# Global attention of a macaron block: one sigmoid instruction over two banks, and value products of four heads issued together

## The chip, the cores and the metric

The kernel runs on one core of one Trainium2 chip. A core has five engines with instruction queues of their own: TensorE (matrix products, written to the accumulation memory PSUM, which has eight banks of 512 fp32 columns on 128 partitions), ScalarE (activations such as the sigmoid), VectorE, GpSimd and SyncE (which issues transfers). The engines meet through semaphores: an instruction can wait until a semaphore has reached a value, and adds to one when it is done. The metric is the device time of one execution in microseconds; 3705.6 us is the median of three runs before (3697.82 to 3710.14).

## The reference, cut to what matters

The input is 4 batches of 512 tokens with 128 features. The block is: layer norm, half of a six-layer windowed-attention stack added, layer norm, a global attention added, layer norm, half of the same stack again. The change lies in the global attention, which has 16 heads of 8 features and a sigmoid in place of the softmax:

```python
scores = jnp.einsum('bhqd,bhkd->bhqk', q, k) * SCALE
w = jax.nn.sigmoid(scores)
w = w / (w.sum(axis=-1, keepdims=True) + EPS)
out = jnp.einsum('bhqk,bhkd->bhqd', w, v)
out = out.transpose(0, 2, 1, 3).reshape(B, S, H)
return jnp.einsum('bsh,oh->bso', out, Wo)
```

Each batch and head has a 512 x 512 matrix of scores, so 4 x 16 of these are made, put through the sigmoid and multiplied with the values.

## The kernel before, in words

The program is a row of blocks with a barrier of all engines between them: norm, stack, norm, global attention (`global_attention`, from line 1288), norm, stack, norm. Work of one block never runs beside work of the next.

Inside the global attention, each engine has its own instruction list, written out by hand. The 16 heads form 4 groups of 4 (`GROUPS`, `HPG`). The work on scores is cut into *units*: a unit is one batch, one group, one key tile of 128 keys (`t`), and one half `h` of the group, that is two heads, for all 512 queries. `unit(n)` gives these for unit number n; a batch has 32 units, the whole 128. `h` changes fastest, then the key tile, then the group.

For one unit TensorE does two things. `score(n)` (line 1344) makes two fp16 products of 128 x 512, one per head, into banks `ps[2h]` and `ps[2h+1]`: keys on the partitions, queries in the columns. It waits until the sigmoid of unit n-2, the last to read the same two banks, is done (semaphore `g_act_sig`). `apply(n)` (line 1354) multiplies the sigmoid's result with the values of the two heads: two fp32 products with a stationary operand of 128 x 32, the output on the 32 partitions of head i = 2h + j of the group, in bank `ps[4 + g % 2]`. Thus each product uses one of four column groups of TensorE's array, 32 columns wide. It adds up over the four key tiles. The value operand has a column of ones, so that the sum of the weights comes out with it. An fp32 product stands in the trace as two records. TensorE's list is: `score(n)`, then `apply(n-2)`, for n from 0 to 129, with some other products between.

ScalarE's list (line 1439) has for each unit two sigmoids of 128 x 512, each from one bank into one half of a buffer slot `sig[n % 4]`; there are four slots, and the slot is free when `apply(n-4)` is done (`g_pe_o`).

Between these lies the staging of the next batch: `project` (line 1324) makes queries and keys at the units of `STAGE_AT`, ScalarE makes an fp16 copy (`high`, line 1410), VectorE builds the score operands (`split`, line 1462); `value` makes the values. `collect` on ScalarE (line 1424) copies a finished group out of PSUM two units into the next group; `gather` and `output` on TensorE (lines 1367 and 1379) and `normalise` on VectorE divide by the sums and apply the output weights, a batch later.

Of the kernel before, what the change touches and what calls it, by code (L numbers as in the profile page):

```python
# [5 lines left out]
F32 = mybir.dt.float32  # L6
# [3 lines left out]
ACT = mybir.ActivationFunctionType  # L10
AX = mybir.AxisListType

P = 128
# [24 lines left out]
HPG = 4  # L38
# [41 lines left out]
def build(nc, x_in, gWq, gWk, gWv, gWo, Wqkv, q_scale, k_scale, Wo, ln_g, ln_b, W1, b1, W2, b2,  # L80
          rope_in, ident_in, mask_in, slot_in, sel_in, out):
    ctx = ExitStack()
    with ctx:
# [68 lines left out]
        gel = sb("gel", [P, 2, SEQ])  # L152
        hid = sb("hid", [P, 3, SEQ])

        ps = [ctx.enter_context(nc.psum_tensor(f"ps{i}", [P, 512], F32)) for i in range(4)]
        sv_all = ctx.enter_context(nc.psum_tensor("sv_all", [P, 1024], F32))
        ps += [sv_all[:, 0:512], sv_all[:, 512:1024]]
        ps += [ctx.enter_context(nc.psum_tensor(f"ps{i}", [P, 512], F32)) for i in range(6, 8)]
# [1129 lines left out]
        def global_attention():  # L1288
# [15 lines left out]
            def unit(n):  # L1304
                b, u = divmod(n, UNITS)
                return b, u // PER_GROUP, (u // 2) % TILES, u % 2

            with nc.Block() as block:
# [13 lines left out]
                @block.tensor  # L1322
                def _(pe):
                    def project(b, j):

                        g, k = divmod(j, 2)
                        i = 8 * b + j
                        if i >= 2:
                            pe.wait_ge(g_dve_st, i - 1)
                        if b >= 2 and j < 2:  # L1330
                            pe.wait_ge(g_dve_x, b - 1)
                        if b and j == 6:
                            pe.wait_ge(g_act_v, b + 1)
                        pe.matmul(ps[6 + k][:, :], gw_qk[:, k, g, :, :, :].rearrange("p i r d -> p (i r d)"),
                                  xs[:, b, :], start=True, stop=True).then_inc(g_pe_q, 1)

                    def value(b):
                        pe.wait_ge(g_dve_st, 8 * b + (5 if b else 7))
                        for t in range(TILES):
                            last = pe.matmul(ps[6][:, t * P:(t + 1) * P], xs[:, b, t * P:(t + 1) * P], gwT[:, 2, :],  # L1340
                                             start=True, stop=True)
                        last.then_inc(g_pe_v, 1)

                    def score(n):
                        b, g, t, h = unit(n)
                        pe.wait_ge(g_dve_st, 8 * b + 2 * g + 2)
                        if n >= 2:
                            pe.wait_ge(g_act_sig, n - 1)
                        for j in range(2):
                            i = 2 * h + j  # L1350
                            last = pe.matmul(ps[i][:, :], k_st[:, g, i, t * P:(t + 1) * P], q_st[:, g, :], start=True, stop=True)
                        last.then_inc(g_pe_s, 1)

                    def apply(n):
                        b, g, t, h = unit(n)
                        pe.wait_ge(g_act_v, b + 1)
                        pe.wait_ge(g_act_sig, n + 1)
                        if t == 0 and h == 0 and GROUPS * b + g >= 2:
                            pe.wait_ge(g_act_o, GROUPS * b + g - 1)
                        for j in range(2):  # L1360
                            i = 2 * h + j
                            last = pe.matmul(ps[4 + g % 2][32 * i:32 * i + 32, :], vaug[b % 2][:, t, HPG * g + i, :],
                                             sig[:, n % 4, j, :], start=t == 0, stop=t == TILES - 1,
                                             skip_group_check=True)
                        last.then_inc(g_pe_o, 1)

                    def gather(b):

                        pe.wait_ge(g_act_o, GROUPS * (b + 1))
                        pe.wait_ge(g_dve_st, 8 * min(b + 2, BATCHES))  # L1370
                        pe.wait_ge(g_act_v, min(b + 2, BATCHES))
                        if b:
                            pe.wait_ge(g_dve_x, b)
                        for k in (1, 0):
                            for g in range(GROUPS):
                                last = pe.matmul(ps[6 + k][:, :], sel[:, k, g, :], og[:, g, :], start=g == 0, stop=g == GROUPS - 1)
                            last.then_inc(g_pe_nd, 1)

                    def output(b):
                        pe.wait_ge(g_dve_r, 3 * (b + 1))  # L1380
                        pe.matmul(ps[6][:, :], gwT[:, 3, :], att, start=True, stop=True).then_inc(g_pe_wo, 1)

                    pe.wait_ge(g_zero, 2)
                    pe.wait_ge(g_act_w, 1)
                    for j in range(8):
                        project(0, j)
                    value(0)
                    total = UNITS * BATCHES
                    for n in range(total + 2):
                        if n < total:  # L1390
                            score(n)
                        if n >= 2:
                            apply(n - 2)
                        if n >= total:
                            continue
                        b, u = divmod(n, UNITS)
                        if b and u == ND_AT:
                            gather(b - 1)
                        if b and u == WO_AT:
                            output(b - 1)  # L1400
                        if b + 1 < BATCHES and u in STAGE_AT:
                            project(b + 1, STAGE_AT[u])
                        if b + 1 < BATCHES and u == V_AT:
                            value(b + 1)
                    gather(BATCHES - 1)
                    output(BATCHES - 1)

                @block.scalar
                def _(act):
# [29 lines left out]
                    for n in range(UNITS * BATCHES):  # L1439
                        b, g, t, h = unit(n)  # L1440
                        act.wait_ge(g_pe_s, n + 1)
                        if n >= 4:
                            act.wait_ge(g_pe_o, n - 3)
                        for j in range(2):
                            last = act.activation(sig[:, n % 4, j, :], ps[2 * h + j][:, :], ACT.Sigmoid, scale=GD ** -0.5)
                        last.then_inc(g_act_sig, 1)

                        u = n % UNITS
                        if n > 2 and u % PER_GROUP == 2:
                            collect(*divmod(n // PER_GROUP - 1, GROUPS))  # L1450
                        if u >= 1 and b + 1 < BATCHES:
                            if u - 1 in STAGE_AT:
                                high(b + 1, STAGE_AT[u - 1])
                            if u - 1 == V_AT:
                                value(b + 1)
                        if u == UNITS - 1 and b + 1 < BATCHES:
                            high(b + 1, STAGE_AT[u])
# [149 lines left out]
```

## Time and profile before

| what | us |
|---|---|
| median of three runs | 3705.6 |
| profiled execution, span (the page has no other time for it) | 3698.0 |
| TensorE busy | 3345.2 (90%) |
| VectorE busy | 2824.4 (76%) |
| GpSimd busy | 2338.6 (63%) |
| ScalarE busy | 2242.4 (61%) |

The engines are PE (TensorE's products), PEld (its loads of the stationary operand), ACT (ScalarE), DVE (VectorE), POOL (GpSimd) and SP (SyncE). Busy times are unions of the instructions' spans, shares are of the whole span, and a stage can have other limits than the whole. Ends of products are modelled, so starts are the safer numbers. In the names, `oT` is the memory in which the sigmoid's results `sig` lie, `sv_all` holds the banks 4 and 5 of the value products, `ps` the other banks, `w_stage` and `arena` hold the values of even and odd batches, `qT` the collected groups. A granted clock of 1.00 is 2.4 GHz for TensorE, 0.50 is 1.2 GHz.

### The profile page before, as it was taken

The numbers are of one execution on the slowest core, as the hardware profiler recorded it, in microseconds if no ns is written. First come the engines' busy times: TensorE is split into PE (matmuls) and PEld (weight loads), VectorE is DVE, ScalarE is ACT, GpSimd is POOL, SyncE is SP. The second block draws the span as 40 slices with busy tenths as digits, with TensorE's granted clock in tenths as the row PEclk, the third lists the DMA queues.
The fourth block names the chain that finished last, engine by engine and source line by source line (L and its number), as shares of the span: only waits on it lengthen the run. The fifth ranks groups of instructions, "written<-read, shape, count | busy, mean of one in ns | idle before, by whom it ended". The sixth has DMA issues, their size and how long they took to land. (4 is left out here: it accounts for less than half of the span.)

```text
span 3698.0 us, 147404 instructions
## 1 busy us (share of the span) xinstructions
PE 3345.2 (90%) x61692; PEld 2152.2 (58%) x61692; DVE 2824.4 (76%) x4178; ACT 2242.4 (61%) x4098; POOL 2338.6 (63%) x2167
## 2 busy tenths in 40 slices
PE   5899999999989999986998889999999999999997
PEld 2666666666666666663222566666666666666664
DVE  4888888888887888873232877878888888888883
ACT  3566766666665666652664555656666666566663
POOL 4777777776676787761000767667677767667762
PEclk8999999999999999997999999999999999999998
DMA  4334334333333333321000223333333323323321
GB/s 121 80 79 126 85 88 115 80 101 100 80 97 96 84 104 81 85 62 33 1 1 6 74 72 82 82 78 94 82 80 95 91 67 103 74 68 102 82 65 38
DMA packets 216860, 289.97 MB, mean 78 GB/s; under 512 B 61068, under 2 KB 105864, under 8 KB 215304
## 3 DMA queue, kind: packets, MB, share of 16 engines
q1 hardware_dynamic: 216200, 280.54, 29.4%
q8 instruction: 491, 8.04, 0.9%
q14 instruction: 169, 1.38, 0.1%
HBM read 43.43 MB, written 10.49 MB: 15 GB/s over the span
## 5 line engine op out<-in xcount | busy, mean ns | idle before, releaser
L1165 POOL TENSOR_TENSOR rot<-t 128x512 f32<-128x512 f32 x768 | 974.4, 1272 | 310.8 <-DVE t L1024 303.4
L1171 POOL TENSOR_TENSOR qkn<-rot,rn 128x512 f32<-128x512 f32 x768 | 792.1, 1042 | 180.8 <-DVE rn L1047 180.8
L1023 DVE TENSOR_TENSOR t<-ps,table 128x512 f32<-128x512 f32 x768 | 525.8, 685 | 155.2 <-ACT sq L853 148.7
L1177 POOL TENSOR_TENSOR prob<-prob,rsum 128x512 f32<-128x512 f32 x192 | 296.7, 1545 | 394.4 <-DVE rsum L1066 393.7
L1024 DVE TENSOR_TENSOR t<-ps,table 128x512 f32<-128x512 f32 x768 | 521.7, 679 | 0.0
L692 PE MATMUL sv_all<-pT,arena 64*64 64x32 f32 x24576 | 418.9, 221 | 85.4 <-issue 85.4
L624 PE MATMUL ps<-w_pair,in_hi 128*128 128x512 f16 x1152 | 450.1, 391 | 34.7 <-POOL in_lo L1192 15.7
L853 ACT ACTIVATE sq<-ps 128x512 f32<-128x512 f32 x768 | 443.3, 600 | 38.6 <-PE ps L626 36.8
L859 ACT ACTIVATE arena<-ps 128x512 f32<-128x512 f32 x384 | 226.5, 590 | 393.4 <-PE ps L626 390.2
L1030 DVE TENSOR_REDUCE n<-sq 128x16 f32<-128x1024 f32 x384 | 464.0, 1208 | 0.0
L692 PEld LDWEIGHTS sv_all<-pT,arena 64*64 64x64 f32 x24576 | 391.3, 136 | 124.5 <-issue 124.4
L648 PE MATMUL ps<-ident,qkn 128*128 128x128 f32 x3072 | 455.8, 279 | 5.9 <-issue 3.4
L625 PE MATMUL ps<-w_pair,in_hi 128*128 128x512 f16 x1152 | 447.5, 388 | 4.7 <-issue 4.7
L626 PE MATMUL ps<-w_pair,in_lo 128*128 128x512 f16 x1152 | 447.0, 388 | 3.5 <-issue 3.5
L648 PEld LDWEIGHTS ps<-ident,qkn 128*128 128x128 f32 x3072 | 369.5, 143 | 123.3 <-issue 39.5
L886 ACT ACTIVATE oT<-sv_all 128x512 f32<-128x512 f32 x384 | 208.4, 595 | 282.0 <-PE sv_all L692 282.0
L665 PE MATMUL sv_all<-kT,qT 64*32 64x64 f32 x24576 | 305.0, 228 | 75.0 <-issue 74.9
L706 PE MATMUL ps<-oT,wo_sb 128*128 128x256 f32 x1536 | 364.9, 381 | 0.7 <-issue 0.7
L665 PEld LDWEIGHTS sv_all<-kT,qT 64*32 64x32 f32 x24576 | 263.5, 106 | 168.4 <-issue 167.9
L879 ACT ACTIVATE pT<-ps 128x512 f32<-128x512 f32 x384 | 212.9, 596 | 225.3 <-PE ps L678 224.5
L1054 DVE TENSOR_REDUCE smax<-sv_all 128x16 f32<-128x1024 f32 x192 | 234.0, 1219 | 115.1 <-PE sv_all L665 114.8
L706 PEld LDWEIGHTS ps<-oT,wo_sb 128*128 128x128 f32 x1536 | 285.4, 191 | 47.2 <-issue 3.8
(125 smaller groups left out, 5100.3 us busy)
## 6 DMA issues: line engine op xcount, KB each, us to landing
arena<-arena SPq DMA_DIRECT2D x1152, 128.0 KB, 2.4
arena<-arena SPq DMA_DIRECT2D x768, 64.0 KB, 2.0
w_pair<-w_split SPq DMA_DIRECT2D x44, 256.0 KB, 4.6
w_stage<-in_L_ffn_Wqkv SPq DMA_DIRECT2D x6, 1536.0 KB, 8.5
w_split<-split SPq DMA_DIRECT2D x30, 256.0 KB, 2.5
wo_sb<-in_L_ffn_Wo SPq DMA_DIRECT2D x12, 512.0 KB, 4.3
xsh<-xs SPq DMA_DIRECT2D x48, 128.0 KB, 2.5
f_in<-xs SPq DMA_DIRECT2D x48, 128.0 KB, 2.2
```

What stands on the lines that cost most here:

```text
L624: pe.matmul(dst, in_hi[:, q, cols], wcols(w_hi), start=True, stop=False)
L625: pe.matmul(dst, in_hi[:, q, cols], wcols(w_lo), start=False, stop=False)
L626: return pe.matmul(dst, in_lo[:, q, cols], wcols(w_hi), start=False, stop=True)
L648: last = pe.transpose(tr[c % 2][:, i * P:(i + 1) * P], qkn[:, 0, c, i * P:(i + 1) * P], ident[:, :])
L665: last = pe.matmul(sv[par][w * WIN:(w + 1) * WIN, pair * KEYS:(pair + 1) * KEYS], qT[r, p, pair, w * WIN:(w + 1) * WIN], kT[r, p, pair, w ...
L692: last = pe.matmul(sv[half_of][par * DH:(par + 1) * DH, j * P + w * WIN:j * P + (w + 1) * WIN], vw[r, v, w, j * P + par * DH:j * P + (par ...
L706: last = pe.matmul(fa[:, 0:2 * P], wo_sb[:, c, :], oT[:, c, cols], start=c == 0, stop=c == PAIRS - 1)
L1023: dve.tensor_tensor(t1[:, b, :].rearrange("p (h d) -> p h d", d=DH), src, cos, ALU.mult)
L1024: dve.tensor_tensor(t2[:, b, :].rearrange("p (h k d) -> p h k d", k=2, d=hd), halves, sin, ALU.mult).then_inc(dve_rot, 1)
L1030: dve.tensor_reduce(n2[:, 2 * h:2 * h + 2, :], sq[:, 2 * h:2 * h + 2, :].rearrange("p c (h d) -> p (c h) d", d=DH), axis=AX.X, op=ALU.add) ...
L1165: pool.tensor_tensor(rot[:, c, :], t1[:, c % 2, :], t2[:, c % 2, :], ALU.add).then_inc(pool_add, 1)
L1171: pool.tensor_tensor(qkn[:, 0, c, :].rearrange("p (h d) -> p h d", d=DH), rot[:, c, :].rearrange("p (h d) -> p h d", d=DH), rn[:, c, :].un ...
```

## The change

Two things are changed, both in the global attention. First, banks 0 to 3 are now declared as two tensors `duo` of 1024 columns, two adjacent banks each, and ScalarE has one sigmoid of 128 x 1024 for a unit in place of two of 128 x 512. Second, TensorE issues `apply` only after every odd unit's scores, then for both units of a key tile at once: four value products on four column groups in a row. The order of TensorE's list becomes score(2m), score(2m+1), apply(2m-2 and 2m-1). `apply` waits for the sigmoids of both units, and adds to `g_pe_o` after the second and after the fourth product. Buffers and all other waits stay as they are. (The list of `ps` slices has the same banks as before.)

```diff
-        ps = [ctx.enter_context(nc.psum_tensor(f"ps{i}", [P, 512], F32)) for i in range(4)]
+        duo = [ctx.enter_context(nc.psum_tensor(f"duo{i}", [P, 1024], F32)) for i in range(2)]
+        ps = [duo[i // 2][:, 512 * (i % 2):512 * (i % 2 + 1)] for i in range(4)]
...
                     def apply(n):
-                        b, g, t, h = unit(n)
+
+                        b, g, t, _ = unit(n)
                         pe.wait_ge(g_act_v, b + 1)
-                        pe.wait_ge(g_act_sig, n + 1)
-                        if t == 0 and h == 0 and GROUPS * b + g >= 2:
+                        pe.wait_ge(g_act_sig, n + 2)
+                        if t == 0 and GROUPS * b + g >= 2:
                             pe.wait_ge(g_act_o, GROUPS * b + g - 1)
-                        for j in range(2):
-                            i = 2 * h + j
+                        for i in range(HPG):
                             last = pe.matmul(ps[4 + g % 2][32 * i:32 * i + 32, :], vaug[b % 2][:, t, HPG * g + i, :],
-                                             sig[:, n % 4, j, :], start=t == 0, stop=t == TILES - 1,
+                                             sig[:, (n + i // 2) % 4, i % 2, :], start=t == 0, stop=t == TILES - 1,
                                              skip_group_check=True)
-                        last.then_inc(g_pe_o, 1)
+                            if i % 2:
+                                last.then_inc(g_pe_o, 1)
...
-                        if n >= 2:
-                            apply(n - 2)
+                        if n >= 2 and n % 2:
+                            apply(n - 3)
...
-                        for j in range(2):
-                            last = act.activation(sig[:, n % 4, j, :], ps[2 * h + j][:, :], ACT.Sigmoid, scale=GD ** -0.5)
-                        last.then_inc(g_act_sig, 1)
+                        act.activation(sig[:, n % 4, :, :], duo[h][:, :].rearrange("p (j t) -> p j t", j=2),
+                                       ACT.Sigmoid, scale=GD ** -0.5).then_inc(g_act_sig, 1)
```

## Rows read from the trace of the kernel before

**Rows 1.** The page: span, and busy time by engine.
```profile
span 3698.0 us, 147404 instructions
PE 3345.2 (90%) x61692; PEld 2152.2 (58%) x61692; DVE 2824.4 (76%) x4178; ACT 2242.4 (61%) x4098; POOL 2338.6 (63%) x2167
```

**Rows 2.** Order in time (start, length, instruction): the stage's first scores, last addition.
```profile
1751.05 1.91 PE L1351 MATMUL ps<-arena 128*128 128x512 f16 x4
...
2007.27 0.69 DVE L1488 TENSOR_TENSOR resid<-resid,ps 128x512 f32<-128x512 f32 x1 [1.22 <-PE ps L1381]
```

**Rows 3.** Busy time by stretch: 62 us of the stage; clock after the engines.
```profile
core 0: us, PE busy (x) PEld busy (x) DVE busy (x) ACT busy (x) POOL busy (x), PEclk, DMA share, GB/s
1812.00:1874.00 62.00, 62.00 (x224) 15.14 (x222) 17.54 (x21) 37.99 (x73) 0.00 (x0) 1.00 0.00 1
```

**Rows 4.** Groups of instructions, 1750 to 1998 us: busy, mean ns | idle before.
```profile
L1445 ACT ACTIVATE oT<-ps 128x512 f32<-128x512 f32 x256 | 138.7, 595 | 83.4 <-PE ps L1351 83.4
L1351 PE MATMUL ps<-arena 128*128 128x512 f16 x256 | 77.8, 387 | 1.5 <-ACT oT L1445 1.5
L1362 PE MATMUL sv_all<-oT,w_stage 128*32 128x512 f32 x256 | 67.3, 605 | 0.0
L1362 PE MATMUL sv_all<-oT,arena 128*32 128x512 f32 x256 | 66.3, 604 | 0.3 <-ACT oT L1445 0.3
...
L1415 ACT ACTIVATE qkn<-ps 128x512 f16<-128x512 f32 x25 | 15.1, 604 | 4.9 <-PE ps L1334 4.9
L1428 ACT ACTIVATE qT<-sv_all 128x512 f32<-128x512 f32 x16 | 9.7, 605 | 1.2 <-PE sv_all L1362 1.2
```

**Rows 5.** Waits, 1750 to 1998 us: total us, times, longest.
```profile
ACT oT L1445 <- PE ps L1351: 83.4, 92, 7.4
...
PE ps L1351 <- ACT oT L1445: 1.5, 1, 1.5
```

**Rows 6.** Order in time, TensorE, three units of the steady part.
```profile
1755.94 0.60 PE L1351 MATMUL ps<-arena 128*128 128x512 f16 x2
1756.48 1.05 PE L1362 MATMUL sv_all<-oT,w_stage 128*32 128x512 f32 x4
1757.46 0.60 PE L1351 MATMUL ps<-arena 128*128 128x512 f16 x2
...
1758.98 0.39 PE L1351 MATMUL ps<-arena 128*128 128x512 f16 x1
```

**Rows 7.** Order in time, ScalarE, the same stretch.
```profile
1756.59 1.09 ACT L1445 ACTIVATE oT<-ps 128x512 f32<-128x512 f32 x2 [0.33 <-PE ps L1351]
1758.11 1.09 ACT L1445 ACTIVATE oT<-ps 128x512 f32<-128x512 f32 x2 [0.43 <-PE ps L1351]
```

**Rows 8.** Order in time, TensorE, the last units of the stage.
```profile
1994.44 1.07 PE L1362 MATMUL sv_all<-oT,arena 128*32 128x512 f32 x8
1995.77 1.05 PE L1362 MATMUL sv_all<-oT,arena 128*32 128x512 f32 x4 [0.27 <-ACT oT L1445]
```

**Rows 9.** The score line: durations in ns, least, median, greatest.
```profile
L1351 PE MATMUL ps<-arena x256: 376/379/634, 1751.1 to 1994.1; 128*128 128x512 f16 x128
```

**Rows 10.** Groups of instructions, whole span: ScalarE from SBUF to SBUF.
```profile
L873 ACT ACTIVATE prob<-prob 128x1024 f32<-128x1024 f32 x192 | 202.9, 1057 | 96.6 <-DVE prob L1056 93.5
...
L919 ACT ACTIVATE sqd<-xc 128x512 f32<-128x512 f32 x48 | 31.0, 645 | 0.1
```

**Rows 11.** Order in time, ScalarE: the first six sigmoids.
```profile
1753.21 3.04 ACT L1445 ACTIVATE oT<-ps 128x512 f32<-128x512 f32 x6
```

**Rows 12.** Groups of instructions, whole span: VectorE's reductions of 1024 columns.
```profile
L1030 DVE TENSOR_REDUCE n<-sq 128x16 f32<-128x1024 f32 x384 | 464.0, 1208 | 0.0
L1054 DVE TENSOR_REDUCE smax<-sv_all 128x16 f32<-128x1024 f32 x192 | 234.0, 1219 | 115.1 <-PE sv_all L665 114.8
```

**Rows 13.** Order in time, ScalarE, the last sigmoids.
```profile
1994.54 1.08 ACT L1445 ACTIVATE oT<-ps 128x512 f32<-128x512 f32 x2 [0.43 <-PE ps L1351]
```

**Rows 14.** Order in time, TensorE: a projection and the next scores.
```profile
1777.22 1.12 PE L1334 MATMUL ps<-xs,rot 128*128 128x512 f32 x2
1778.18 0.59 PE L1351 MATMUL ps<-arena 128*128 128x512 f16 x2
```

**Rows 15.** Order in time, TensorE: one gather.
```profile
1820.76 7.13 PE L1376 MATMUL ps<-qT,sel 128*128 128x512 f32 x16
```

**Rows 16.** Busy time by stretch, ahead of the stage and in the first stack.
```profile
1726.30:1736.60 10.30, 4.68 (x10) 1.36 (x8) 5.36 (x8) 3.50 (x11) 0.00 (x0) 1.00 0.12 29
1736.60:1740.00 3.40, 3.31 (x4) 1.17 (x4) 1.35 (x3) 0.60 (x1) 2.70 (x4) 0.50 1.07 370
995.90:1006.10 10.20, 7.18 (x244) 4.94 (x243) 5.78 (x11) 6.56 (x13) 4.00 (x5) 1.00 0.10 32
```

## The prediction, made before the change was timed

> **What bounds the kernel now.** I read the page first: TensorE is busy 90% of the span, more than any other engine [rows 1]. That is an average over several stages, so the stage of the change comes next: global attention, whose first score starts at 1751.05 and whose last addition ends at 2007.27 + 0.69 = 2007.96 us [rows 2], 257 us between two barriers. In a stretch of 62 us of it TensorE is busy 62.00 us, ScalarE 37.99, VectorE 17.54, GpSimd nothing, at a granted clock of 1.00 [rows 3]. So TensorE sets the pace there, and the groups of instructions say with what: 256 records of score products (L1351) and 512 of value products (L1362: 256 products, each fp32 product is two records); ScalarE has 256 sigmoids of 595 ns [rows 4]. The waits say who is late: ScalarE waited 83.4 us for the scores, 92 times, while scores waited for a sigmoid once, 1.5 us, at the start [rows 5]. Last I read the order in time. A unit (two heads, one key tile) is a period: scores start at 1755.94, 1757.46, 1758.98, thus 1.52 us; the value products start 0.54 after the scores and end the unit 0.98 later [rows 6]. The sigmoids start 0.65 after the scores and are done 1.09 later [rows 7], and are used only two units later. In that period ScalarE is idle 0.43.
>
> **The change part by part.** The unit of count is the pair of units (four heads, one key tile), of which there are 64; a pair costs 2 x 1.52 = 3.04 us now.
>
> *Value products of four heads together.* This is the term that decides. Today two heads on two of the four column groups take 0.98 us; if four heads on four column groups take the same, half of that goes. The trace of before holds this very case once: after the last score, the value products of units 125 and 126 follow each other with nothing between, heads 2, 3 and then 0, 1, on four different column groups. They stand as one entry of 8 records in 1.07 us [rows 8], where 4 records take 1.05 [rows 6]. So the four groups run beside each other, and two heads more cost 0.02. I take 0.98 + 0.02 = 1.00 us for four heads. The bound from above is that they take turns, 2 x 0.98 = 1.96.
>
> *Two scores in a row.* Two score records take 0.60 us [rows 6] and one 379 ns [rows 9], so one follows the other by 0.22, and a score of two records holds TensorE for 0.44. The other 0.10 of the 0.54 up to the value products belongs to the passage to them, and there is one such passage in a pair now in place of two. A pair then asks of TensorE 0.44 (even score) + 0.54 (odd score and passage) + 1.00 = 1.98 us. Gain before any new wait: 1.06 us a pair, 64 x 1.06 = 67.8 us.
>
> *One sigmoid over 1024 columns.* A ScalarE instruction over 128x1024 took 1057 ns, one over 128x512 between the same kinds of memory 645 [rows 10]: 412 ns for 512 columns more. From PSUM 512 columns take 595 [rows 4], so 1024 should take some 1.01 to 1.02 us; I take 1.02. Bounds: two of today's overlapped ones, 1.09 [rows 7], from above, and six in a row in 3.04, which is 0.49 each or 0.98 for two [rows 11], from below. That the source lies in two banks I cost at nothing: VectorE's reduction over the two-bank sv_all takes 1219 ns and the like one out of one SBUF tile 1208 [rows 12]. Two sigmoids back to back: today two of 0.595 stand in 1.09, so the second overlaps by 0.10; two long ones take 2 x 1.02 - 0.10 = 1.94. Alone the merged sigmoid gains nothing: ScalarE had idle time already. What it does is shorten the pair on ScalarE from 2.18 to 1.94, which counts only now that TensorE wants 1.98.
>
> *The new wait.* Score n waits for sigmoid n-2, since two score buffers are all there is; TensorE takes instructions in order, so the value products behind a waiting score wait too. Before, that sigmoid was long done. Now follow the chain from the end of an odd sigmoid: TensorE starts the next odd score 0.14 later (the last value products start at 1995.77, the last sigmoid ended at 1994.54 + 1.08 = 1995.62 [rows 8, 13]); 0.54 to the value products; 1.00 for them; then the even score, whose sigmoid starts 0.65 after it; then two sigmoids, 1.94. Sum: 0.14 + 0.54 + 1.00 + 0.65 + 1.94 = 4.27 us. The odd sigmoid at its end is four units after the one it began with, so that is the cost of two pairs (two such chains run interleaved): 2.13 us a pair against 1.98 that TensorE itself needs. In a plain pair TensorE therefore waits 0.15.
>
> The Trainium skill says in TensorEngine Tiling (Array Packing), section PSUM Bottleneck, that tiling speeds up TensorE but not the emptying of PSUM, which can become the bottleneck. The chain above is that rule in this kernel: the 0.15 is what rows give for it, and the page has no figure.
>
> *The staging beside it.* Plain pairs are 40; in the other 24 a projection of the next batch (0.96: starts 1777.22 and 1778.18 [rows 14]) lies between the scores, so TensorE's own need is 2.94, while the chain grows by at most the copy that ScalarE makes of it, 604 ns less 0.10 of overlap [rows 4]. There TensorE stays the bound; for single collisions I allow 0.15 a pair. The 16 collects on ScalarE (605 ns [rows 4]) lengthen one of the two interleaved chains by 0.5 each; half of it, 0.25, shows in the end. VectorE's work, the gather and output products, the loads (early in the stage) and all other stages are untouched. The wait for a free sigmoid buffer (four of them, as before) asks for value products that end while the next even score runs, 0.65 before the sigmoid could start: not late.
>
> Sum of waits: 40 x 0.15 + 24 x 0.15 + 16 x 0.25 = 6.0 + 3.6 + 4.0 = 13.6 us. **Net gain: 67.8 - 13.6 = 54 us.** The stage falls from 257 to about 203 us, and as barriers stand on both sides, all of it comes off the end. On the profiled execution, whose span is 3698.0 [rows 1] and for which the page gives no time beside it, that is 3644. The span lies 7.6 below the median of the runs shown (3705.6), which went from 3697.8 to 3710.1; on the median it is 3705.6 - 54 = 3652 us.
>
> **The rivals.**
> *A, no new wait to speak of*: if the handshakes hide, the whole 67.8 stays: 3638. For it: the chain exceeds TensorE's need by 7% only. Against: the chain is added from rows that each show a latency that isn't hidden when it ends last.
> *B, the four column groups share something* (the feed of the moving operand, say) and take turns: a pair needs 0.44 + 0.54 + 1.96 = 2.94 of TensorE, gain 0.10 x 64 = 6 us: 3699, no change that can be measured. For it: only two groups work in the steady loop, and four were seen once. Against: that one entry, 8 records in 1.07 [rows 8]. Partial sharing lies between.
> The Trainium skill, in TensorE: Matmul & The Clock Gate, Part 3, Measured speedup vs the span model, gives 3.07 times for four small matmuls packed by rows and 2.38 for three by columns, thus not the full factor. By 3.07 (an estimate from that page) the four would cost 4/3.07 = 1.30 of one, the gain would shrink by some 18 us and the time be near 3670; the trace shows 1.02 of two for them.
> *C, the sigmoid ends late*: each at 1.09 without overlap and the handshake twice as long: 0.28 + 0.54 + 1.00 + 0.65 + 2.18 = 4.65, thus 2.33 a pair, 0.19 x 40 = 8 us more: 3660. It lies in the range.
> *D, slower: TensorE's clock falls in this stage*, because TensorE now waits in each pair. At the lower level (0.50, 1.2 GHz) four score records took 1.91 us [rows 2] and a single one 634 ns [rows 9], (1.91 - 0.63)/3 = 0.43 a step in place of 0.22, and all else of TensorE doubles alike: 64 x 1.98 = 127 us of pairs, and some 56 of staging (24 projections of 0.96, four gathers of 7.1 [rows 15], four outputs) would add up to 183. With half of the stage at that level the time is 3652 + 92 = 3744; it beats the gain from 54/183 = 30% of the stage on. For it: a stretch ahead of the stage with TensorE busy 4.68 of 10.30 us was followed by one at 0.50 [rows 16]. Against: another with TensorE busy 7.18 of 10.20 us kept 1.00 [rows 16], and here it would be idle about 0.3 in 4.27.
>
> **How the numbers follow.** Forecast with C 82%, A 7%, B 6% (half of it in partial sharing, still faster), D 5%, of which one in five too short to matter. Changes under 0.3% (11 us) can't be told from none here. Faster by more: 82 + 7 + 3 = 92%; same 4%; slower 4%. The likeliest time is 3652. The range: down to A, 3638, which the runs' own spread may reach as well; up to C and partial sharing with half that spread, 3660 + 6 and 3670: I take 3638 to 3672 and leave out full turns and D.
>
> **What would show it.** In the profile after: value products as entries of 8 records in about 1.07 us (B: about 2); sigmoids 128 of 128x1024 at 1.02 us; scores of two units in a row; pairs at 1.98 to 2.3 us; new waits of TensorE for ScalarE at L1351, 10 to 20 us in all (A: next to none); the stage about 203 us long with the clock at 1.00 (D: 0.50 in it). Wrong would be a stage over 215 us, or a gain that the second half of the kernel gives back.

## The result, and the profile after

The changed kernel took 3656.75 us (median of 4 runs, 3656.24 to 3662.30) against 3701.71 before (3693.50 to 3710.14) on the same chip: a ratio of 0.9873, with a 95% interval from 0.985 to 0.9895. That is faster by 45 us, inside the forecast range. Two later comparisons of the same two kernels gave 0.9902 (0.9884 to 0.9921) and 0.9896 (0.9878 to 0.9914), or 36 and 39 us. So the change is worth 36 to 45 us, and the stage of the change alone became 54 us shorter. The rest of this text is about that 54 and about the 9 to 18 us that are missing behind it.

The first lines of the page after answer to [rows 1]: the same 61692 products, 57.8 us less of TensorE's busy time, and 43.2 us less span.

```profile
span 3654.8 us, 147212 instructions
...
PE 3287.4 (90%) x61692; PEld 2149.2 (59%) x61692; DVE 2817.2 (77%) x4178; ACT 2230.3 (61%) x3970; POOL 2340.6 (64%) x2167
```

The ends of the stage, as in [rows 2], in order of time (start, length, instruction): from 1748.35 to 1951.42 us, thus 203.1 us in place of 256.9.

```profile
1748.35 1.03 PE L1352 MATMUL duo<-arena 128*128 128x512 f16 x4
...
1950.73 0.69 DVE L1489 TENSOR_TENSOR resid<-resid,ps 128x512 f32<-128x512 f32 x1 [1.22 <-PE ps L1383]
```

Busy time by stretch, first the same 62 us as in [rows 3], then the stage. TensorE is no longer busy all the time (58.80 of 62.00), ScalarE went from 37.99 to 46.50, and the clock is 0.99 over the stage.

```profile
core 0: us, PE busy (x) PEld busy (x) DVE busy (x) ACT busy (x) POOL busy (x), PEclk, DMA share, GB/s
1810.00:1872.00 62.00, 58.80 (x286) 16.54 (x280) 21.47 (x26) 46.50 (x55) 0.00 (x0) 1.00 0.00 1
...
1748.30:1951.50 203.20, 188.93 (x914) 53.10 (x913) 68.83 (x80) 148.09 (x173) 0.00 (x0) 0.99 0.00 1
```

The groups of instructions of the stage answer to [rows 4]: 128 sigmoids of 1026 ns in place of 256 of 595, and the value products busy 34.7 and 34.1 us in place of 67.3 and 66.3, with the same count of records and nearly the same length of one.

```profile
L1446 ACT ACTIVATE oT<-duo 128x1024 f32<-128x1024 f32 x128 | 126.7, 1026 | 41.4 <-PE duo L1352 40.7
L1352 PE MATMUL duo<-arena 128*128 128x512 f16 x256 | 74.1, 384 | 7.1 <-ACT oT L1446 7.1
L1363 PE MATMUL sv_all<-oT,w_stage 128*32 128x512 f32 x256 | 34.7, 616 | 0.0
L1363 PE MATMUL sv_all<-oT,arena 128*32 128x512 f32 x256 | 34.1, 604 | 0.7 <-ACT oT L1446 0.7
```

The waits (total us, times, longest) answer to [rows 5]. Scores wait for a sigmoid 20 times, not once; ScalarE still waits for scores 40.7 us.

```profile
ACT oT L1446 <- PE duo L1352: 40.7, 40, 7.0
...
PE duo L1352 <- ACT oT L1446: 7.1, 20, 2.3
```

And the order in time on TensorE, as in [rows 6]. Four score records (two units) and eight records of value products alternate, and once in two pairs the second score is late: it starts 0.76 after the first (1757.10 to 1757.86), where 0.44 is its place. That is 0.32, of which the view counts 0.15 as a wait, since ends of products are modelled. From one late score to the next, 1757.86 to 1762.10, two pairs take 4.24 us.

```profile
1757.10 0.60 PE L1352 MATMUL duo<-arena 128*128 128x512 f16 x2
1757.86 0.59 PE L1352 MATMUL duo<-arena 128*128 128x512 f16 x2 [0.15 <-ACT oT L1446]
1758.38 1.07 PE L1363 MATMUL sv_all<-oT,w_stage 128*32 128x512 f32 x8
1759.38 1.04 PE L1352 MATMUL duo<-arena 128*128 128x512 f16 x4
1760.35 1.07 PE L1363 MATMUL sv_all<-oT,w_stage 128*32 128x512 f32 x8
1761.34 0.60 PE L1352 MATMUL duo<-arena 128*128 128x512 f16 x2
...
1762.10 0.59 PE L1352 MATMUL duo<-arena 128*128 128x512 f16 x2 [0.15 <-ACT oT L1446]
```

Where did the rest go? The profiled span fell by 43.2: the stage gave 53.8, the first stack 2.2 and the parts between 0.6, but the second stack, whose code is the same, took 1667.7 us in place of 1654.3 and gave 13.4 back. The experiments had two questions: what in the stage brings the 54, and why does the second stack get longer?

### The profile page after: what moved, and what is told of

Same layout as the page of the kernel before. It is cut to its first block and busy times, and to the rows that moved or that the text cites. A ratio compares the mean times of both kernels' runs of the same rounds, so it can differ in the third digit from the quotient of the medians.

```text
span 3654.8 us, 147212 instructions
## 1 busy us (share of the span) xinstructions
PE 3287.4 (90%) x61692; PEld 2149.2 (59%) x61692; DVE 2817.2 (77%) x4178; ACT 2230.3 (61%) x3970; POOL 2340.6 (64%) x2167
## 3 DMA queue, kind: packets, MB, share of 16 engines
q8 instruction: 491, 8.04, 0.9%
## 5 line engine op out<-in xcount | busy, mean ns | idle before, releaser
L1024 DVE TENSOR_TENSOR t<-duo,table 128x512 f32<-128x512 f32 x768 | 526.5, 686 | 156.0 <-ACT sq L854 144.4
L1025 DVE TENSOR_TENSOR t<-duo,table 128x512 f32<-128x512 f32 x768 | 522.4, 680 | 0.0
L625 PE MATMUL duo<-w_pair,in_hi 128*128 128x512 f16 x1152 | 452.1, 392 | 34.6 <-POOL in_lo L1193 15.7
L860 ACT ACTIVATE arena<-duo 128x512 f32<-128x512 f32 x384 | 226.8, 591 | 403.5 <-PE duo L627 400.5
L854 ACT ACTIVATE sq<-duo 128x512 f32<-128x512 f32 x768 | 443.7, 600 | 39.9 <-PE duo L627 38.5
L649 PE MATMUL duo<-ident,qkn 128*128 128x128 f32 x3072 | 456.6, 280 | 9.0 <-issue 6.9
L626 PE MATMUL duo<-w_pair,in_hi 128*128 128x512 f16 x1152 | 449.8, 390 | 5.1 <-issue 5.1
L627 PE MATMUL duo<-w_pair,in_lo 128*128 128x512 f16 x1152 | 449.3, 390 | 4.9 <-issue 4.9
L649 PEld LDWEIGHTS duo<-ident,qkn 128*128 128x128 f32 x3072 | 370.3, 143 | 125.5 <-issue 41.2
L880 ACT ACTIVATE pT<-duo 128x512 f32<-128x512 f32 x384 | 212.9, 597 | 228.2 <-PE duo L679 227.5
```

The source lines that it names most:

```text
L625: pe.matmul(dst, in_hi[:, q, cols], wcols(w_hi), start=True, stop=False)
L626: pe.matmul(dst, in_hi[:, q, cols], wcols(w_lo), start=False, stop=False)
L627: return pe.matmul(dst, in_lo[:, q, cols], wcols(w_hi), start=False, stop=True)
L649: last = pe.transpose(tr[c % 2][:, i * P:(i + 1) * P], qkn[:, 0, c, i * P:(i + 1) * P], ident[:, :])
L1024: dve.tensor_tensor(t1[:, b, :].rearrange("p (h d) -> p h d", d=DH), src, cos, ALU.mult)
L1025: dve.tensor_tensor(t2[:, b, :].rearrange("p (h k d) -> p h k d", k=2, d=hd), halves, sin, ALU.mult).then_inc(dve_rot, 1)
```

## The experiments on the stage

Stage and second stack are in us from the profiled execution; the ratio is against the kernel before on the same chip, with its 95% interval.

| run | stage | second stack | ratio |
|---|---|---|---|
| before | 256.9 | 1654.3 | 1 |
| the change, first | 203.1 | 1667.7 | 0.9873 (0.985 to 0.9895) |
| the change, again | 202.0 | 1668.0 | 0.9902 (0.9884 to 0.9921) |
| merged sigmoid only | 256.8 | 1661.2 | 1.0008 (0.9991 to 1.0025) |
| four heads only | 205.6 | 1669.9 | 0.9906 (0.9888 to 0.9923) |
| four heads on two column groups | 243.5 | 1671.5 | 1.0003 (0.999 to 1.0016) |
| value products after the even score | 203.1 | 1668.4 | 0.9903 (0.9881 to 0.9926) |
| six slots only (its control) | 203.0 | 1674.7 | 0.9899 (0.9875 to 0.9923) |
| 768 of 1024 columns in the sigmoid | 195.8 | 1673.0 | one run |

**The change again**, with no edit, for the spread of stage and second stack.

> The changed kernel, unaltered, for more runs and a second profile. In the first profile the attention stage (first score to last addition) fell from 256.9 to 203.1 us, 53.8 less, but the span only by 43.2: the second stack, whose code is the same, took 1667.7 us after and 1654.3 before. Theory: the stacks wander by some 10 us from execution to execution, so here the stage is 203 us again (within 1) and the two stacks together may come out anywhere between 3295 and 3325; the median gain over the kernel before is between 45 and 55. Rival: the change itself slows the second stack; then it takes 1662 to 1670 us again while the first stays near 1650, and the gain stays at 40 to 46.

Stage 202.0, second stack 1668.0: the longer second stack was there again. The gain of 36 us lies under both the 45 to 55 of the theory and the 40 to 46 of its rival, but the first stack stayed at 1650.4, as the rival has it.

**The merged sigmoid only.** The kernel before, with:

```diff
-                        for j in range(2):
-                            last = act.activation(sig[:, n % 4, j, :], ps[2 * h + j][:, :], ACT.Sigmoid, scale=GD ** -0.5)
-                        last.then_inc(g_act_sig, 1)
+                        act.activation(sig[:, n % 4, :, :], duo[h][:, :].rearrange("p (j t) -> p j t", j=2),
+                                       ACT.Sigmoid, scale=GD ** -0.5).then_inc(g_act_sig, 1)
```

> The first half of the change alone: one sigmoid of 1024 columns, value products for two heads after each score as before. Theory: TensorE sets the pace of the stage and ScalarE had 0.43 us idle in each unit, so a sigmoid that is shorter by 0.06 brings nothing: a unit stays at 1.52 us, the stage at 257 (255 to 258), the time at that of before, ratio 0.997 to 1.003. Rival: the sigmoid brings a part of the gain; 0.07 us for each of 128 units would be 9 us, stage 248.

The stage stays at 256.8, ratio 1.0008. In the order in time a unit is still 1.52 us (1755.25 to 1756.77): TensorE doesn't notice that ScalarE has less to do.

```profile
1755.25 0.60 PE L1352 MATMUL duo<-arena 128*128 128x512 f16 x2
1755.79 1.05 PE L1363 MATMUL sv_all<-oT,w_stage 128*32 128x512 f32 x4
1756.77 0.60 PE L1352 MATMUL duo<-arena 128*128 128x512 f16 x2
```

**Four heads only.** The changed kernel with the two sigmoids of 512 columns put back (the same diff the other way).

> The second half alone: four value products together, two sigmoids of 512 columns for a unit. Theory (a chain of handshakes over two pairs of units): 0.14 + 0.54 + 1.00 + 0.65 + 2 x 1.09 = 4.51 us in place of 4.27, so plain pairs at 2.25 in place of 2.13; over 40 plain pairs 5 us, and some 2 in the staged ones: stage 208 to 212 us, thus 45 to 49 less than before. Rival (TensorE's own need of 1.98 decides and the chain does not matter): stage 203 as with both halves.

Stage 205.6: shorter than the expected 208 to 212. The chain grows as told, but by less. The wait shown once in two pairs is 0.28 in place of 0.15, and two pairs take 4.37 us (1758.47 to 1762.84) against 4.24:

```profile
1758.47 0.59 PE L1352 MATMUL duo<-arena 128*128 128x512 f16 x2 [0.28 <-ACT oT L1447]
1758.99 1.07 PE L1363 MATMUL sv_all<-oT,w_stage 128*32 128x512 f32 x8
1759.99 1.04 PE L1352 MATMUL duo<-arena 128*128 128x512 f16 x4
...
1762.84 0.38 PE L1352 MATMUL duo<-arena 128*128 128x512 f16 x1 [0.28 <-ACT oT L1447]
```

So the value products bring 51.3 of the stage's 53.8 us without the merged sigmoid, and the merged sigmoid 2.5 to 3.6 (205.6 to 203.1 or 202.0), and only where the four heads stand beside it. The times of the whole kernel do not tell this small part from none (ratios 0.9906 and 0.9902).

**Four heads on two column groups.** All four products of a key tile go to the column groups of its first two heads (the sums of two heads fall on each other).

```diff
-                            last = pe.matmul(ps[4 + g % 2][32 * i:32 * i + 32, :], vaug[...],
+                            last = pe.matmul(ps[4 + g % 2][32 * (i % 2):32 * (i % 2) + 32, :], vaug[...],
```

> The changed kernel, but the four value products of a pair use two column groups only, heads 0 and 2 the first, heads 1 and 3 the second (their sums then fall on each other, so the output is not the reference's). Theory: the gain is that four column groups run beside each other; two products on one group take turns, 1.96 us for the four in place of 1.00, a pair 0.44 + 0.54 + 1.96 = 2.94, TensorE without waits, the stage at 248 to 252 us, the time 4 to 9 below that of before. Rival: what counts is that the scores and the value products change over half as often, whatever the groups; then the stage stays below 215.

The eight records take 1.91 us in place of 1.07, so products on one column group take turns, and the stage is back at 243.5:

```profile
1770.60 0.60 PE L1352 MATMUL duo<-arena 128*128 128x512 f16 x2
1771.04 1.02 PE L1335 MATMUL ps<-xs,rot 128*128 128x512 f32 x2
1771.90 0.59 PE L1352 MATMUL duo<-arena 128*128 128x512 f16 x2
1772.43 1.91 PE L1363 MATMUL sv_all<-oT,w_stage 128*32 128x512 f32 x8
1774.27 0.61 PE L1352 MATMUL duo<-arena 128*128 128x512 f16 x2
```

That is less than the expected 248 to 252: from 1772.43 to the next score the four heads take 1.84, where I had 1.96, and a projection straight behind a score takes 0.86 (1771.04 to 1771.90), not the 0.96 of [rows 14]. The kernel as a whole was no faster than before (1.0003, where 4 to 9 us were expected): in the profile the second stack took 17.2 us more, which is over the 13.4 that the stage gave.

The Trainium skill states for TensorE, in TensorE: Matmul & The Clock Gate, Part 3, Measured speedup vs the span model, 2.38 times for three tiles packed by columns. No run here has its three; four heads on four column groups took 1.07 us, on two groups 1.91, and two heads on two groups 1.05. So twice the groups carry twice these fp32 products of 512 columns in 0.02 us more, and the measurement decides; products on one group alone were not run.

**The wait moved: value products after the even score.** With six sigmoid buffers in place of four (two more in a tensor idle at that time), the collects one unit later, and the value products one unit later, behind the even score (the diff shows the last of these alone):

```diff
-                        if n >= 2 and n % 2:
-                            apply(n - 3)
+                        if n >= 4 and n % 2 == 0:
+                            apply(n - 4)
```

> The changed kernel with six buffer slots for sigmoids in place of four, the value products of a pair issued after the next but one even score (two units later than in the change plus one), and the collects one unit later. Theory (the chain of handshakes makes the new waits of some 13 us): the value products then lie outside the chain from a sigmoid's end over the next score to the next sigmoid, the chain needs 0.14 + 0.65 + 1.02 + 0.92 = 2.73 at most for two scores that are both ready early, TensorE's own need of 1.98 a pair decides, plain pairs go from 2.13 to 2.0, and the stage from 202 or 203 us to 189 to 193. Rival (ScalarE with 1.94 a pair plus its copies is a bound by itself): the stage stays at 200 or above.

A miss: 203.1 in place of 189 to 193. The late score is still there (0.76 after the one ahead of it), but now it is the even one:

```profile
1775.27 0.61 PE L1357 MATMUL duo<-arena 128*128 128x512 f16 x2
1776.03 0.59 PE L1357 MATMUL duo<-arena 128*128 128x512 f16 x2 [0.15 <-ACT oT L1451]
1776.55 1.06 PE L1368 MATMUL sv_all<-prob,w_stage 128*32 128x512 f32 x8
1777.55 1.04 PE L1357 MATMUL duo<-arena 128*128 128x512 f16 x4
```

The chain is the same from either side: with two score buffers, whichever score stands straight ahead of the value products has them between itself and the next one's sigmoid. So by this reading the place of the value products, kept together, doesn't shorten it; a shorter sigmoid, a quicker handshake or a third pair of score banks could, and of these the shorter sigmoid was tried. (Its control with only the six buffers: expected and measured alike, 203.0.)

> The changed kernel with six buffer slots, the order of the work as in the change: the control for the run with the later value products. Theory: a free slot is not what is late, so the stage stays at 202 to 203 us. Rival: sigmoids wait for slots; then the stage falls here by 5 to 13 us already.

**A shorter sigmoid.** Each sigmoid covers 384 of the 512 columns of each head (the rest is left out), so the chain is shorter and TensorE's work the same.

```diff
-                        act.activation(sig[:, n % 4, :, :], duo[h][:, :].rearrange("p (j t) -> p j t", j=2),
+                        act.activation(sig[:, n % 4, :, 0:384], duo[h][:, :].rearrange("p (j t) -> p j t", j=2)[:, :, 0:384],
```

> The change, but each sigmoid takes 384 of 512 columns of each head, 768 in all (the last quarter of each head's queries gets old data, so the output is not the reference's). It takes the suspected cost of the chain away: a sigmoid falls from 1.026 to 0.81 us, a pair of them from 1.94 to 1.52, the chain from 4.27 to 3.85 for two pairs or 1.93 a pair, which is under TensorE's own need of 1.98. Theory: the new waits of TensorE vanish, the stage falls by 8 to 13 us to 190 to 195. Rival (the waits come from something other than the sigmoids, such as VectorE's splits or a fixed delay of the handshake): the stage stays above 199.

Stage 195.8, a little over the expected 190 to 195. The sigmoid takes 810 ns, the plain pairs have no wait (1760.90 to 1762.87, thus 1.97 a pair; 1.98 was worked out), and of the 7.1 us of waits of scores for a sigmoid, of which 2.3 are one wait at the start of the stage, 2.0 are left (the wait at the start, 2.0, stands under VectorE here):

```profile
1760.90 1.04 PE L1352 MATMUL duo<-arena 128*128 128x512 f16 x4
1761.87 1.07 PE L1363 MATMUL sv_all<-oT,w_stage 128*32 128x512 f32 x8
1762.87 1.04 PE L1352 MATMUL duo<-arena 128*128 128x512 f16 x4
```

```profile
PE duo L1352 <- ACT oT L1446: 2.0, 9, 0.2
```

So the chain of ScalarE is worth 7 of the 203 us. What is left above TensorE's own need is told below.

## The experiments on the second stack

The second stack runs the same instructions on the same data in every kernel. Waits of TensorE there that the profile puts down to no other engine ("issue") grew; before, then after:

```profile
PE sv_all L692 <- issue: 46.0, 33, 3.0
PE sv_all L665 <- issue: 38.3, 31, 2.2
```

```profile
PE sv_all L693 <- issue: 47.0, 34, 3.4
PE sv_all L666 <- issue: 45.5, 34, 2.5
PE duo L649 <- issue: 5.2, 4, 2.4
```

All such waits together are 90.4 us before and 106.7 after. Nearly all of them stand among the small products (64x64 and smaller): 84.3 of the 90.4 and 92.5 of the 106.7. One profile proves little here, since the stacks wander: the first stack, ahead of which TensorE's list is the same in all kernels, took 1639.1 to 1664.8 us over the 14 profiles. But the ratios above come from repeated runs and say the same: 54 us off 3705.6 would be 0.985, and the five comparisons with a stage of 202 to 203 us gave 0.987 to 0.990.

One thing differs for TensorE ahead of the second stack: it has 64 semaphore instructions less, as half of the `apply` calls are gone, so all code behind stands 64 places earlier. ScalarE's list is shorter as well, by 128 sigmoids, but that is not it: the merged sigmoid only has the shorter list of ScalarE and TensorE's old one, with 1661.2 and no loss beside its unchanged stage (1.0008); four heads only has it the other way round, with 1669.9 and 0.9906 for a stage that is 51.3 us shorter. So the place of TensorE's code is suspected. This can be tried by padding: `project` of the first batch gets waits that are already fulfilled (two such waits make one instruction).

```diff
+                        for _ in range(16 if b == 0 else 0):
+                            pe.wait_ge(g_zero, 2)
```

This is 64 instructions in the changed kernel, and so the old position. With 32 in place of 16 it is 128, thus 64 beyond the old position. In the kernel before, 48 make 192 instructions: 64 short of 256, so that code which comes in blocks of 256 would lie in them as in the changed kernel. (That number was a guess.)

> The changed kernel with 64 more semaphore instructions in TensorE's list, on semaphores long reached, put where TensorE is idle for 2 us ahead of each of the first eight projections of the stage. The change had taken 64 such instructions out of the list; now all later code stands where it stood before. Theory: TensorE's instructions arrive in packets of 16 KB (256 instructions of 64 bytes), and where a packet ends inside a burst of 256 small products the engine runs dry, so the second stack's time hangs on the position of its code; with the old position it takes 1652 to 1663 us as in the two profiles of kernels with the old list, in place of 1667 to 1672 in the four with the new one, TensorE's idle time without a visible cause falls there from 103 to 110 us to 90 to 101, and the whole time falls by 5 to 15 us below that of the change (ratio to the kernel before 0.985 to 0.988 in place of 0.990). Rival: the stacks only wander; then the second stack and the ratio (0.990) stay as with the change.

> The kernel before with 192 more semaphore instructions at the same places, that is 64 fewer by the count within packets of 256. The stage is the old one (257 us, at most 2 us more, from the first score on). Theory of the code's position: the second stack takes 1665 to 1673 us as in the change, the whole time rises by 5 to 15 us, ratio 1.002 to 1.004. Rival (the stacks wander): ratio 0.999 to 1.001 and the second stack anywhere between 1650 and 1672.

> The change again, on the same chip and beside the same runs of the kernel before as the padded kernels of this call. Stage 202 to 203 us. Theory of the code's position: second stack 1666 to 1676 us, TensorE's idle time without a visible cause in it 103 to 118 us, time 36 to 46 below the kernel before.

> The change with 64 more semaphore instructions once more, now beside the change itself on one chip. Theory of the code's position: 5 to 15 us below the change, with the stage the same at 203 us, and TensorE's idle time without a visible cause in the second stack at 90 to 101 us. Rival (wander): within 4 us of the change.

> The change with 128 more semaphore instructions, a third position of the second stack's code, 64 instructions beyond the one it had in the kernel before. The theory says that the idle time without a visible cause is a property of the position, but not which way it goes here: it may lie between 75 and 120 us in the second stack, and the stack's time should follow it, at 1562 us plus that idle time, within 8. The stage stays at 203 us. If instead the idle time is that of the kernel with 64 more (90 to 101), the position matters less finely than 64 instructions.

| run | position | "issue" in the second stack | second stack | median | ratio |
|---|---|---|---|---|---|
| change, padded 64 | as before | 97.2 | 1664.4 | 3650.2 | 0.9851 (0.9828 to 0.9874) |
| change, padded 64, again | as before | 102.6 | 1662.2 | 3651.2 | 0.9847 (0.9824 to 0.987) |
| change, padded 128 | 64 later | 101.7 | 1652.9 | 3652.0 | 0.9849 (0.9829 to 0.9869) |
| change, no edit, beside the last two | 64 earlier | 110.4 | 1673.0 | 3667.0 | 0.9896 (0.9878 to 0.9914) |
| before, padded 192 | 192 later | 117.9 | 1668.2 | 3728.7 | 1.0063 (1.0041 to 1.0085) |

The padded change and the plain one ran on one chip: 3651.2 and 3652.0 against 3667.0, so 15 to 16 us come back from instructions that do nothing. Busy time by stretch of the second stack, the plain change and then the padded one:

```profile
1977.70:3650.70 1673.00, 1519.75 (x30287) 1027.48 (x30288) 1341.71 (x2015) 1010.44 (x1847) 1133.26 (x1051) 0.97 0.31 79
```

```profile
1976.60:3638.80 1662.20, 1516.70 (x30287) 1027.81 (x30288) 1349.91 (x2015) 1012.06 (x1847) 1133.68 (x1051) 0.97 0.31 79
```

These are 10.8 us of length, but TensorE's busy time differs by 3.0 only and its mean granted clock not at all: the rest is time in which TensorE has nothing to run. And the padding that lengthens the kernel before (padded 192) took its second stack from 1654.3 to 1668.2, about where the change alone puts it. Over the 14 profiles the stack falls into two ranges that don't touch: 1652.9 to 1664.4 at the old position or 64 later (5 profiles), 1667.7 to 1674.7 in the others (9: all with the changed order of value products and no padding, and the kernel before with 192). A line fitted through all 14 gives 1534.5 + 0.89 x issue + 0.34 x (us at the granted clock 0.50), with no run more than 3.2 us off. So idle time of TensorE goes almost fully into the length, and a part of the spread within a position is the clock (85 to 135 us at the lower level).

Of the expectations here two were off by more than 2 us. Padded 128 ended at 1652.9, below the 1656 to 1672 that the line drawn for it gives, with only 85 us at the lower clock; and padded 192 cost 23 us, more than the 5 to 15. In its profile, the part between the first stack and the stage, where the padding stands, is 5 us longer (50.0 against 45.1). Three were missed by a little: padded 64 had a second stack of 1664.4 for at most 1663, and its repeat 102.6 us of idle time for at most 101 and 15.8 us of gain over the change for at most 15.

What stands between position and idle time can be read from the traces: TensorE runs out of fetched code. The page has a transfer queue for instructions (queue, packets, MB, share of the transfer engines):

```profile
q8 instruction: 491, 8.04, 0.9%
```

Its packets carry 8.04 MB / 491 = 16.4 KB each. TensorE's records (61692 products, as many loads, 2329 semaphore and other instructions in the change) are 125713 / 491 = 256 to a packet, and the kernel before with 192 more has 492 packets. Counted through in order, 930 of the 944 idle times over 0.6 us without a visible cause, in the 14 second stacks, stand at one and the same place in each 256 instructions, whatever the kernel (padded or not), and each of the 930 ends 1.0 to 2.0 us after a packet has landed. Padding moves them. Here is one burst of 128 small products in the plain change (beside the padded ones), then in the padded 64 (again):

```profile
2451.47 1.95 PE L693 MATMUL sv_all<-pT,arena 64*64 64x32 f32 x118
2455.14 0.36 PE L693 MATMUL sv_all<-pT,arena 64*64 64x32 f32 x10 [1.73 <-issue]
```

```profile
2458.60 1.48 PE L693 MATMUL sv_all<-pT,arena 64*64 64x32 f32 x86
2461.17 0.83 PE L693 MATMUL sv_all<-pT,arena 64*64 64x32 f32 x42 [1.09 <-issue]
```

TensorE stops after 118 products in one and after 86 in the other, 32 earlier, which is 64 instructions, as each product has a load of its own. Where the boundary falls in a burst decides whether it costs: of the boundaries in the first 64 products of such a burst 1 of 1364 has an idle time over 0.6 us, of the later ones 818 of 1324. So the place of the code chooses which boundaries cost. How much a whole position costs was not worked out from this, and no run moved the fetches alone.

## Why the prediction was right, and the step that was not

**Right: the value products.** Four heads take 1.00 us (1758.38 to 1759.38) as taken from the single entry of [rows 8]; on two groups they take 1.84. Rival B is false.

**Right: the merged sigmoid alone is worth nothing.** 256.8 against 256.9, 1026 ns against 1.02 us.

**Right: the chain.** 4.24 us for two pairs against 4.27, with TensorE's own need 2 x 1.97 (the short sigmoid shows it bare), thus 0.30 of waiting in two pairs, for 2 x 0.15 in the forecast. Rivals A (no waits) and C (sigmoid late, 4.65) are false; even two sigmoids of 512 columns in place of the long one gave 4.37. And with the chain made shorter A's 67.8 still doesn't come whole: the short sigmoid gained 256.9 - 195.8 = 61.1.

The rule of TensorEngine Tiling (Array Packing), PSUM Bottleneck, that the Trainium skill gives, held: with faster value products the emptying of PSUM sets part of the pace, by 7 of 203 us.

**Two sizes inside the stage, which cancel.** From the starts of neighbouring products, each kind of step at its 10th percentile, TensorE's need fell from 252.4 to 182.3 us, by 70.1 and not 67.8. Most of the 2.3 more are the projections: straight behind a score and without a wait they take 0.86 and not 0.96. Of the 24, 21 stand behind a score (units 30 and 31 are one pair, so the staged pairs are 21 and not the 24 of the prediction), and 21 times 0.10 is 2.1. Waits over that rose from 2.6 to 19.0, by 16.4 and not 13.6. (How the steps are sorted into kinds moves need and waits by up to 3 us against each other, and their net not at all.) The term mis-sized there is the staging, 3.6: from the same starts, TensorE waits 5.3 us ahead of the 21 projections, and those that waited take 0.93 to 0.96 again, 1.0 more in all, thus 6.3. The short sigmoid took about 7 off the 19.0 and left about 12. Part of the staging's waits has a cause that I named only as untouched: VectorE's work on the next batch's operands. Before, no projection waited; now the view counts 3.5 us of waits of projections, 3.0 of it for VectorE, which is busy 68.8 us in the stage as it was before (68.6), while TensorE's time got shorter:

```profile
1776.52 0.60 PE L1352 MATMUL duo<-arena 128*128 128x512 f16 x2
1777.54 1.13 PE L1335 MATMUL ps<-xs,rot 128*128 128x512 f32 x2 [0.41 <-DVE arena L1476]
1778.50 0.59 PE L1352 MATMUL duo<-arena 128*128 128x512 f16 x2
```

Net, 70.1 - 16.4 = 53.7, for 54 in the forecast. That it is so near is luck: the two errors, 2.3 and 2.8, cancel.

**False: the clock falls (D).** TensorE idles some 14 us in the stage and the granted clock is 0.99 over it, 1.00 in the 62 us.

**The step that failed: "all other stages are untouched", and with it "all of it comes off the end".** The barriers do pass the 54 us on, but the second stack took 13 to 19 us more (1667.7 to 1673.0 in three profiles of the plain change against 1654.3), which leaves the 36 to 45 that were measured. The prediction's own last sign of being wrong, a gain that the second half of the kernel gives back, thus came true for 9 to 18 of the 54 us. That the position of the code is the cause is shown by the 15 to 16 us that padding gives back and by the idle times that move with it. With the padding the gain is 3705.6 - 3651.2 = 54 us (ratio 0.9847, the kernel before at 3705.6 on that chip), which is what the sum said; the time of 3652 was met by the padded kernel, and the plain one came within 5 us of it partly by luck: 9 us of the gain were missing, but the kernel before ran at 3701.7, 4 below the median that I started from.

The change with the padding beats both kernels: 0.9847 and 0.9849 of before, and 15 us below the plain change on the same chip.

## What to carry to other kernels

When products use only a part of the array's column groups, issue those of different groups in a row: 8 records took 1.07 us where 4 took 1.05. Then write the handshake with the engine that empties PSUM as a chain around the loop, since with two buffers it was the next bound here, and the one other order that was tried did not move it away. And compare a stage's own gain with the whole kernel's: code that no one edited can give part of it back when its place changes, and some dozens of instructions that do nothing, put ahead of it, tell that apart from a cause in the data.

## What the runs showed of the hardware that was not expected

TensorE can stop at the end of each 256 of its instructions until the next packet of code has landed, and did so mostly late in bursts of 128 small products, for 90 to 116 us of a second stack. Which of these ends cost depends on the position of the code: 64 instructions less ahead of the second stack cost 15 us of 3651, and 192 more lengthened that stack by 14 in its profile. A projection behind a score takes 0.86 us, and 0.96 behind value products; it takes 0.93 to 0.96 behind a score too when it had to wait. A score's last record holds TensorE 0.31 us ahead of value products and 0.22 ahead of another score. Two banks read by one ScalarE instruction of 1024 columns cost nothing extra that shows: 1026 ns, where one such instruction between SBUF tiles took 1057 [rows 10].
